# First feed-forward of a fused sequence block: the inner layer's first quarter as fp32 products, and GpSimd's weight preparation in another order

## Chip, cores and metric

One Trainium2 chip, a program on all 8 cores, each of which computes one of eight independent sequences with the same instructions. The metric is device microseconds of the slowest core. Within a core five engines run their own instruction lists and wait for each other by semaphores: TensorE (PE), VectorE (DVE), ScalarE (ACT), GpSimd (POOL) and SyncE (SP), which here only issues DMAs.

## What is computed

A macaron block on x of 8 x 1024 x 128: half a feed-forward, a mixer, and the same half feed-forward again (same weights).

```python
x = x + 0.5 * ffn(layernorm(x))        # FFN 1
x = x + mixer(layernorm(x))
x = x + 0.5 * ffn(layernorm(x))        # FFN 2

def ffn(x):                            # inner layer of 512 = 4 quarters of 128
    h = gelu(x @ ternary(W1).T + b1)
    return h @ ternary(W2).T + b2

def mixer(u):
    z = rmsnorm(u, pre_norm_w) @ in_proj_w.T           # 3 x 128 columns
    x2, x1, v = split(causal_conv3(z, short_w) + short_b)
    xv = x1 * v
    y = (long_conv(xv, h) + xv * D_skip) * x2          # h from poles and residues
    y = y @ out_proj_w.T + u
    zm = rmsnorm(y, post_norm_w)
    return y + (gelu(zm @ l1_w.T) * (zm @ l2_w.T)) @ l3_w.T
```

`ternary(w)` is -1, 0 or 1 by comparison with half the mean of |w|.

## The kernel before

A core holds its 1024 tokens as 8 tiles of 128 tokens in `xres` and works on blocks of two tiles (256 tokens): NB = 4 blocks. Block numbers n run from 0 to 3 in FFN 1 and from 4 to 7 in FFN 2. Every engine's list is written out by hand, in the order in which the code calls its helpers; an engine goes through its list strictly in order.

**A block of a feed-forward.** VectorE takes mean and variance (`stats`: L826, L832, L840), GpSimd raises the variance to the power -0.5 (`ffn1_root`, L1206, called a root below), VectorE normalises (`ffn_norm`, two instructions on L849), TensorE transposes (`ffn_transpose`, L340), ScalarE and VectorE split the result into an fp16 number and its fp16 rest (L646, L865), and `ffn_up` multiplies both by the ternary W1, which is exact in fp16 (L361, L362), for each of the four quarters f. ScalarE takes the Gelu (`ffn_gelu`). `ffn_down` (L364) adds up, for each of the two tiles, bias and four quarters in one bank. A quarter is multiplied in one of two ways. Split: h_hi and h_lo, its fp16 value and rest, by fp16 `w2` (`split_product`, L378 and L379). Wide: the fp32 `h32` by `w2_wide`, the same weights widened to fp32 (L391). Before, in FFN 1, quarters 2 and 3 (f >= NH = 2) are wide, quarter 0 is split by GpSimd (`hidden_lo` of GpSimd, L1219 and L1224) and quarter 1 by VectorE (`hidden_lo` of VectorE, L871 and L875). Where `one_gelu(n, f)` holds, ScalarE computes only h32 and the splitting engine makes h_hi by a copy; elsewhere ScalarE computes the Gelu twice, into h32 and into h_hi. In the trace w2 is called `w`, w2_wide `w_wide` and h32 `h`. `ffn_residual` (L881) adds the result to `xres`.

**Order of TensorE in FFN 1**: up(0), up(1), down(0), up(2), transposes of block 3, down(1), up(3), down(2) with the mixer's first transposes in it, down(3). Then the mixer's projections: `project_v`, `project_x1` and `project_x2` of each block, with `mix_transpose` (L340 on `xin`) of the next one between them. The three taps of the short convolution are products with shifted columns and the weights `wk` (tap times in_proj), again as fp16 parts `wk_hi` and `wk_lo`.

**GpSimd in that time** takes the roots and prepares weights, in the order of L1246 to L1292 (given below as lists): `wprime` (in_proj times norm weight), `wk` in two instructions (two taps, then one), `wk_hi`, `wk_lo` in two halves, `wx2_hi`, `wx2_lo`, and q's lower half (`q_parts[..., 1]`, L1285, `q_pairs` in the trace) for the long convolution. `link` makes GpSimd wait until its own previous instruction is through.

**The long convolution** uses three matrices in which blocks are laid by DMA: `v_mat`, `t_mat` (from a copy of the impulse in DRAM) and `q_mat` (from q_pairs, 8 DMAs). `t_mat` is first cleared by ScalarE, in 8 pieces (`clear_taps`, L635; pieces 2 to 7 behind the Gelus of FFN 1). SyncE issues the DMAs: q's first two, then the four of t_mat, then q's other six. TensorE reads t_mat from L522 on and q_mat from L535 on.

## Time and profile before

| what | us |
|---|---|
| three runs: median (lowest to highest) | 86.66 (86.16 to 86.67) |
| profiled execution: time of its own | 86.56 |
| its span on the slowest core (core 0) | 84.8 |
| spans of all cores | 82.3 to 84.8 |
| busy on core 0: TensorE / VectorE / ScalarE / GpSimd | 72.2 / 68.2 / 52.1 / 43.3 |
| VectorE busy in 12-16, 16-20, 20-24, 24-28, 28-32 us, of 4.00 each | 3.83, 3.93, 3.77, 3.93, 3.83 |
| GpSimd busy in the same stretches | 2.76, 2.76, 3.26, 3.92, 3.08 |
| TensorE busy in the same stretches | 1.45, 4.00, 3.27, 3.41, 3.64 |
| TensorE's granted clock on core 0, in the same stretches | 0.95, 0.63, 1.00, 1.00, 1.00 |

All times of rows are us from the start of the core's span. FFN 1 lies at about 4 to 28.6 us of core 0, the mixer behind it up to about 70, FFN 2 at the end. A busy TensorE overlaps its own products, since they are pipelined: the distance from one start to the next tells more than a product's duration. The profile is of one execution; core 0 is the slowest in it. Where the page says that an engine was idle before a row, it names what ended that.

### The profile page before, as it was taken

The numbers are of one execution on the slowest core, as the hardware profiler recorded it, in microseconds if no ns is written. First come the engines' busy times: TensorE is split into PE (matmuls) and PEld (weight loads), VectorE is DVE, ScalarE is ACT, GpSimd is POOL, SyncE is SP. The second block draws the span as 40 slices with busy tenths as digits, with TensorE's granted clock in tenths as the row PEclk, the third lists the DMA queues.
The fourth block names the chain that finished last, engine by engine and source line by source line (L and its number), as shares of the span: only waits on it lengthen the run. The fifth ranks groups of instructions, "written<-read, shape, count | busy, mean of one in ns | idle before, by whom it ended". The sixth has DMA issues, their size and how long they took to land.

```text
span 84.8 us, 2110 instructions; the slowest of 8 cores (82.3 to 84.8 us)
## 1 busy us (share of the span) xinstructions
PE 72.2 (85%) x760; PEld 60.7 (72%) x760; DVE 68.2 (80%) x213; ACT 52.1 (61%) x135; POOL 43.3 (51%) x67
## 2 busy tenths in 40 slices
PE   3866963797897989996999987999989999989970
PEld 2405632595786878895998946999979999668840
DVE  5955999999999993777995088779798988997770
ACT  3806866696689979649968010466451699956700
POOL 6671095858699969759200003582620306884800
PEclk9999999659999999999999975569999999999997
DMA  1979967100000100784100000000000000002203
GB/s 29 83 208 311 374 209 91 23 4 15 0 8 0 31 0 4 122 127 68 31 0 8 8 0 4 0 0 0 0 12 0 0 0 0 0 0 66 66 4 120
DMA packets 12678, 4.29 MB, mean 51 GB/s; under 512 B 10998, under 2 KB 11896, under 8 KB 12668
## 3 DMA queue, kind: packets, MB, share of 16 engines
q1 hardware_dynamic: 12660, 4.15, 21.4%
q8 instruction: 6, 0.10, 0.5%
q14 instruction: 4, 0.03, 0.1%
q10 hardware_dynamic: 8, 0.01, 0.1%
HBM read 3.07 MB, written 0.56 MB: 43 GB/s over the span
## 4 chain that ended last, share of the span: by engine, by line
PE 41%; DVE 37%; issue 9%; POOL 8%; ACT 2%; POOLq 0%; DVEq 0%; ACTq 0%
DVE xn L849 6%; DVE h_lo L875 5%; POOL rstd L1206 4%; DVE bn L826 4%; PE bank L511 4%; PE bank L547 4%; PE bank L583 3%; PE bank L340 3%; PE banks L522 3%; PE banks L535 3%; PE bank L420 3%; PE bank L421 3%; PE bank L424 3%; DVE quad_of L973 2%; DVE mv L832 2%
## 5 line engine op out<-in xcount | busy, mean ns | idle before, releaser
L1206 POOL TENSOR_TENSOR rstd<-var,mhalf 128x2 f32<-128x2 f32 x12 | 9.1, 754 | 17.6 <-DVE var L840 16.1
L1206 POOL TENSOR_TENSOR r_z<-z_ss,mhalf 128x2 f32<-128x2 f32 x4 | 2.9, 714 | 15.2 <-DVE sq L1098 10.4
L849 DVE TENSOR_SCALAR xn<-xres,mv,rstd 128x128 f32<-128x128 f32 x16 | 8.4, 564 | 1.1 <-POOL rstd L1206 0.8
L391 PE MATMUL bank<-w_wide,h 128*128 128x128 f32 x48 | 9.2, 304 | 0.0
L786 ACT ACTIVATE g<-bank 112x256 f32<-112x256 f32 x12 | 4.6, 382 | 7.0 <-PE bank L571 6.3
L361 PE MATMUL banks<-xnT_hi,w 128*128 128x256 f16 x24 | 6.9, 315 | 1.7 <-DVE xnT_lo L865 1.6
L378 PE MATMUL bank<-w,h_hi 128*128 128x128 f16 x40 | 7.2, 227 | 1.0 <-POOL h_lo L1224 0.6
L1224 POOL TENSOR_TENSOR h_lo<-h,h_hi 128x256 f16<-128x256 f32 x11 | 7.6, 694 | 0.4
L658 ACT ACTIVATE h<-banks,small_in 128x256 f32<-128x256 f32 x18 | 7.3, 478 | 0.3 <-PE banks L362 0.3
L460 PE MATMUL bank<-ones_h 128*128 128x256 f16 x29 | 6.3, 363 | 1.3 <-DVE ones_h L966 1.3
L569 PE MATMUL bank<-zT_hi,l_hi 128*112 128x256 f16 x24 | 7.2, 299 | 0.0
L571 PE MATMUL bank<-zT_hi,l_lo 128*112 128x256 f16 x24 | 7.1, 297 | 0.0
L570 PE MATMUL bank<-zT_lo,l_hi 128*112 128x256 f16 x24 | 7.1, 297 | 0.0
L391 PEld LDWEIGHTS bank<-w_wide,h 128*128 128x128 f32 x48 | 7.1, 203 | 0.1
L379 PE MATMUL bank<-w,h_lo 128*128 128x128 f16 x40 | 7.0, 224 | 0.0
L362 PE MATMUL banks<-xnT_lo,w 128*128 128x256 f16 x24 | 7.0, 319 | 0.0
L583 PE MATMUL bank<-mlpw,gg 112*128 112x128 f32 x48 | 6.1, 277 | 0.3 <-DVE gg L1121 0.3
L583 PEld LDWEIGHTS bank<-mlpw,gg 112*128 112x128 f32 x48 | 5.7, 192 | 0.5 <-DVE gg L1121 0.5
L875 DVE TENSOR_TENSOR h_lo<-h,h_hi 128x256 f16<-128x256 f32 x9 | 5.8, 645 | 0.1
L826 DVE BATCH_NORM_STATS2 bn<-xres 128x6 f32<-128x128 f32 x24 | 5.7, 278 | 0.2
L340 PE MATMUL bank<-ident,xn 128*128 128x128 f32 x16 | 3.8, 325 | 2.2 <-DVE xn L849 2.1
L646 ACT ACTIVATE xnT_hi<-bank 128x256 f16<-128x256 f32 x8 | 3.1, 382 | 4.1 <-PE bank L340 4.0
(170 smaller groups left out, 236.9 us busy)
## 6 DMA issues: line engine op xcount, KB each, us to landing
mlpw<-mlp_w SPq DMA_DIRECT2D x1, 592.0 KB, 7.5
mixw<-mix_w SPq DMA_DIRECT2D x1, 576.0 KB, 6.2
t_mat<-impulse_dram SPq DMA_DIRECT2D x4, 128.0 KB, 3.6
out<-xres SPq DMA_DIRECT2D x3, 128.0 KB, 1.8
xres<-x SPq DMA_DIRECT2D x2, 128.0 KB, 3.5
w_raw<-w1t SPq DMA_DIRECT2D x1, 256.0 KB, 4.8
w_raw<-w2t SPq DMA_DIRECT2D x1, 256.0 KB, 5.3
res_rows<-residue_rows SPq DMA_DIRECT2D x1, 256.0 KB, 5.5
```

The costliest lines, as they stand in the source:

```text
L378: pe.matmul(o, h_hi[:, n % 2, f, cut], w2[:, f, :], start=False, stop=False)
L391: pe.matmul(o, h32[:, n % 2, f, cut], w2_wide[:, f - NH, :], start=False, stop=False)
L569: pe.matmul(o, l12_hi[:, m, :], zT_hi[:, i % 2, :], start=True, stop=False)
L570: pe.matmul(o, l12_hi[:, m, :], zT_lo[:, i % 2, :], start=False, stop=False)
L571: last = pe.matmul(o, l12_lo[:, m, :], zT_hi[:, i % 2, :], start=False, stop=True)
L583: last = pe.matmul(o, gg[:, i, f, cut], l3[:, f, :], start=f == 0, stop=f == NG - 1)
L658: act.activation(h32[:, n % 2, f, :], ps, ACT.Gelu, bias=bias).then_inc(gelu_done, 1)
L826: last = dve.bn_stats(bn[:, which, t, :], xres[:, t, :])
L849: last = dve.tensor_scalar(dst[:, t, :], xres[:, tile, :], mv[:, which, tile, 0:1], rstd[:, which, tile:tile + 1], ALU.subtract, ALU.mult)
L875: dve.tensor_tensor(h_lo[:, n % 2, f, :], h32[:, n % 2, f, :], h_hi[:, n % 2, f, :], ALU.subtract)\
L1206: return pool.tensor_tensor(dst[:, at], src[:, at], mhalf[:, at], ALU.pow)
L1224: pool.tensor_tensor(h_lo[:, n % 2, f, :], h32[:, n % 2, f, :], h_hi[:, n % 2, f, :], ALU.subtract)\
```

## The change

In FFN 1 quarter 0 goes the wide way: `ffn_down` multiplies f = 0, 2 and 3 of blocks 0 to 3 in fp32, with one more widened block of weights (`w2_wide[:, 0, :]`), and only quarter 1 stays split. GpSimd's `hidden_lo` for quarter 0 of blocks 0 to 3 is gone, with its semaphore counts, and so is ScalarE's second Gelu for quarter 0 of blocks 1 and 2. FFN 2 keeps its ways. GpSimd's remaining list of that time is in another order, with q's lower half behind the last of the mixer's roots. SyncE issues all four DMAs of t_mat ahead of all eight of q_mat. The rows of VectorE are the same as before, in the same order.

GpSimd, from `wprime` to `wk_hi` (L1206 and L1198 are the roots, the first of them here that of block 2). Before:

```order
L1267 TENSOR_SCALAR wprime<-mixw,small_in 128x384
L1219 TENSOR_SCALAR h_hi<-h 128x256
L1206 TENSOR_TENSOR rstd<-var,mhalf 128x2
L1224 TENSOR_TENSOR h_lo<-h,h_hi 128x256
L1270 TENSOR_SCALAR w_wide<-w 128x256
L1259 TENSOR_TENSOR wk<-wprime,mixw 128x512
L1206 TENSOR_TENSOR rstd<-var,mhalf 128x2
L1224 TENSOR_TENSOR h_lo<-h,h_hi 128x256
L1259 TENSOR_TENSOR wk<-wprime,mixw 128x256
L1275 TENSOR_SCALAR wk_hi<-wk 128x768
```

Now:

```order
L1263 TENSOR_SCALAR wprime<-mixw,small_in 128x384
L1251 TENSOR_TENSOR wk<-wprime,mixw 128x512
L1198 TENSOR_TENSOR rstd<-var,mhalf 128x2
L1267 TENSOR_SCALAR w_wide<-w 128x256
L1268 TENSOR_SCALAR w_wide<-w 128x128
L1251 TENSOR_TENSOR wk<-wprime,mixw 128x256
L1198 TENSOR_TENSOR rstd<-var,mhalf 128x2
L1271 TENSOR_SCALAR wk_hi<-wk 128x768
```

h_hi and h_lo are gone, the two-tap wk stands ahead of the root of block 2, and w_wide is made in two instructions.

GpSimd behind that, from the mixer's first root to the post-norm weights (`mlpw`). Before:

```order
L1206 TENSOR_TENSOR rstd<-var,mhalf 128x2
L1224 TENSOR_TENSOR h_lo<-h,h_hi 128x256
L1279 TENSOR_TENSOR wk_lo<-wk,wk_hi 128x3x128
L1285 TENSOR_TENSOR q_pairs<-q_all,q_pairs 128x512
L1219 TENSOR_SCALAR h_hi<-h 128x256
L1224 TENSOR_TENSOR h_lo<-h,h_hi 128x256
L1279 TENSOR_TENSOR wk_lo<-wk,wk_hi 128x3x128
L1206 TENSOR_TENSOR rstd<-var,mhalf 128x2
L1289 TENSOR_SCALAR wx_hi<-wprime 128x128
L1290 TENSOR_TENSOR wx_lo<-wprime,wx_hi 128x128
L1206 TENSOR_TENSOR rstd<-var,mhalf 128x2 x2
L1295 TENSOR_SCALAR mlpw<-mlpw,small_in 128x672
```

Now:

```order
L1198 TENSOR_TENSOR rstd<-var,mhalf 128x2
L1260 TENSOR_TENSOR wk_lo<-wk,wk_hi 128x3x128 x2
L1198 TENSOR_TENSOR rstd<-var,mhalf 128x2
L1276 TENSOR_SCALAR wx_hi<-wprime 128x128
L1277 TENSOR_TENSOR wx_lo<-wprime,wx_hi 128x128
L1198 TENSOR_TENSOR rstd<-var,mhalf 128x2 x2
L1281 TENSOR_TENSOR q_pairs<-q_all,q_pairs 128x512
L1284 TENSOR_SCALAR mlpw<-mlpw,small_in 128x672
```

The two halves of wk_lo follow each other, and q_pairs stands behind all four of the mixer's roots.

TensorE, block 0's `ffn_down` (L340 and L334 are the transposes of block 2's xn). Before:

```order
L381 MATMUL bank<-b_rows,ones_h 128x128
L378 MATMUL bank<-w,h_hi 128x128
L379 MATMUL bank<-w,h_lo 128x128
L340 MATMUL bank<-ident,xn 128x128 x2
L391 MATMUL bank<-w_wide,h 128x128 x2
L378 MATMUL bank<-w,h_hi 128x128
L379 MATMUL bank<-w,h_lo 128x128
L381 MATMUL bank<-b_rows,ones_h 128x128
L378 MATMUL bank<-w,h_hi 128x128
L379 MATMUL bank<-w,h_lo 128x128
```

Now:

```order
L375 MATMUL bank<-b_rows,ones_h 128x128
L334 MATMUL bank<-ident,xn 128x128 x2
L383 MATMUL bank<-w_wide,h 128x128 x3
L372 MATMUL bank<-w,h_hi 128x128
L373 MATMUL bank<-w,h_lo 128x128
L375 MATMUL bank<-b_rows,ones_h 128x128
L383 MATMUL bank<-w_wide,h 128x128 x3
```

The transposes no longer stand behind quarter 0's split products; three fp32 products stand for each tile where two did.

```diff
--- before.py
+++ after.py
@@ -72,7 +72,7 @@
         mhalf = sb("mhalf", [P, TILES])
         sm = sb("small_in", [P, SMALL_COLS])
         w1s, w2s, below = sb("w1_raw", [P, FF]), sb("w2_raw", [P, FF]), sb("below", [P, 2, FF])
-        w1, w2, w2_wide = sb("w1", [P, FF], F16), sb("w2", [P, NF, D], F16), sb("w2_wide", [P, NW, D])
+        w1, w2, w2_wide = sb("w1", [P, FF], F16), sb("w2", [P, NF, D], F16), sb("w2_wide", [P, 1 + NW, D])
         b2_part, brow = sb("b2_part", [P, D], F16), sb("b2_rows", [P, D], F16)
         mixw = sb("mixw", [P, MIX_COLS])
         wprime, wk = sb("wprime", [P, 3 * D]), sb("wk", [P, K, 2 * D])
@@ -212,7 +212,7 @@
 
         def one_gelu(n, f):
 
-            return f >= NH or n in (0, NB - 1, 2 * NB - 1) or (n >= NB and f == 1)
+            return f != 1 and n < NB or f >= NH or n in (0, NB - 1, 2 * NB - 1) or (n >= NB and f == 1)
 
         def third_split(n):
 
@@ -306,24 +306,18 @@
                 sp.dma_start(v_mat[rq, :, q * S:(q + 1) * S], v_all[rq]).then_inc(v_placed, 16)
             sp.wait_ge(impulse_ready, 1)
             sp.dma_start(impulse_dram[:, :], impulse[:]).then_inc(impulse_stored, 16)
-            sp.wait_ge(q_zeroed, 1)
-            sp.wait_ge(q_ready, 1)
-
-            def place_q(h, quads):
-                for q in quads:
-                    rq = slice(h * HALF + q * S, h * HALF + (q + 1) * S)
-                    sp.dma_start(q_mat[rq, :, q * C:(q + 1) * C], q_pairs[rq]).then_inc(q_placed, 16)
-
-            place_q(0, range(QUADS // 2))
-
             sp.wait_ge(t_zeroed, ZERO_PIECES)
             sp.wait_ge(impulse_stored, 16)
             for q in range(QUADS):
                 rq = slice(q * C, (q + 1) * C)
                 src = bass.AP(impulse_dram, q * C * HW, [[1, C], [HW, C], [1, C]])
                 sp.dma_start(t_mat[rq, :, rq], src).then_inc(t_placed, 16)
-            place_q(0, range(QUADS // 2, QUADS))
-            place_q(1, range(QUADS))
+            sp.wait_ge(q_zeroed, 1)
+            sp.wait_ge(q_ready, 1)
+            for h in range(2):
+                for q in range(QUADS):
+                    rq = slice(h * HALF + q * S, h * HALF + (q + 1) * S)
+                    sp.dma_start(q_mat[rq, :, q * C:(q + 1) * C], q_pairs[rq]).then_inc(q_placed, 16)
 
             for i in range(NB):
 
@@ -382,17 +376,15 @@
 
                     late = third_split(n)
                     if n == 0:
-                        pe.wait_ge(pool_split, 1)
-                        split_product(0)
                         if between and t == 0:
                             between()
                         pe.wait_ge(w2_wide_ready, 1)
-                    for f in range(NH + late, NF):
-                        pe.matmul(o, h32[:, n % 2, f, cut], w2_wide[:, f - NH, :], start=False, stop=False)
+                    for f in ((NF - 1,) if late else (0, 2, 3)):
+                        pe.matmul(o, h32[:, n % 2, f, cut], w2_wide[:, f - 1 if f else 0, :], start=False, stop=False)
                     if n > NB and between and t == 0:
                         between()
-                    if n > 0:
-                        pe.wait_ge(pool_split, n + 1)
+                    if n >= NB:
+                        pe.wait_ge(pool_split, n - NB + 1)
                         split_product(0)
                     pe.wait_ge(dve_split, n + 1)
                     last = split_product(1, not late)
@@ -650,9 +642,9 @@
                 ps, bias = up_slot(n, f), b1[:, f:f + 1]
 
                 if n >= 2 and f == 0:
-                    act.wait_ge(pool_split, n - 1)
                     act.wait_ge(dve_split, n - 1)
                     if third_split(n - 2):
+                        act.wait_ge(pool_split, n - 1 - NB)
                         act.wait_ge(third_ready, n - 1 - NB)
                 if one_gelu(n, f):
                     act.activation(h32[:, n % 2, f, :], ps, ACT.Gelu, bias=bias).then_inc(gelu_done, 1)
@@ -1263,33 +1255,30 @@
             ffn1_root(1)
             bias_parts()
 
-            pool.wait_ge(mix_loaded, 16)
-            link(pool.tensor_scalar(wprime[:], wins, prew, 1.0, ALU.mult, ALU.mult))
-            hidden_lo(0, 0, lambda: ffn1_root(2))
-            pool.wait_ge(w2_ready, 1)
-            pool.tensor_scalar(w2_wide[:], w2[:, NH:NF, :], 1.0, 1.0, ALU.mult, ALU.mult).then_inc(w2_wide_ready, 1)
-            taps_in(slice(0, K - 1))
-            ffn1_root(3)
-            hidden_lo(1, 0)
-            link(taps_in(slice(K - 1, K)))
-            link(pool.tensor_scalar(wk_hi[:], wk[:], 1.0, 1.0, ALU.mult, ALU.mult))
-
             def taps_lo(part):
                 at = slice(part * D, (part + 1) * D)
                 pool.tensor_tensor(wk_lo[:, :, at], wk[:, :, at], wk_hi[:, :, at], ALU.subtract).then_inc(wk_ready, 1)
 
+            pool.wait_ge(mix_loaded, 16)
+            link(pool.tensor_scalar(wprime[:], wins, prew, 1.0, ALU.mult, ALU.mult))
+            taps_in(slice(0, K - 1))
+            ffn1_root(2)
+            pool.wait_ge(w2_ready, 1)
+            pool.tensor_scalar(w2_wide[:, 1:, :], w2[:, NH:NF, :], 1.0, 1.0, ALU.mult, ALU.mult)
+            pool.tensor_scalar(w2_wide[:, 0, :], w2[:, 0, :], 1.0, 1.0, ALU.mult, ALU.mult).then_inc(w2_wide_ready, 1)
+            link(taps_in(slice(K - 1, K)))
+            ffn1_root(3)
+            link(pool.tensor_scalar(wk_hi[:], wk[:], 1.0, 1.0, ALU.mult, ALU.mult))
             mix_root(0)
-            hidden_lo(2, 0)
             taps_lo(1)
-            pool.wait_ge(q_hi, 1)
-            pool.tensor_tensor(q_parts[:, :, :, 1], q_all[:, :, :], q_parts[:, :, :, 0], ALU.subtract).then_inc(q_ready, 1)
-            hidden_lo(3, 0)
             taps_lo(0)
             mix_root(1)
             link(pool.tensor_scalar(wx2_hi[:], wprime[:, 0:D], 1.0, 1.0, ALU.mult, ALU.mult))
             pool.tensor_tensor(wx2_lo[:], wprime[:, 0:D], wx2_hi[:], ALU.subtract).then_inc(wx2_ready, 1)
             mix_root(2)
             mix_root(3)
+            pool.wait_ge(q_hi, 1)
+            pool.tensor_tensor(q_parts[:, :, :, 1], q_all[:, :, :], q_parts[:, :, :, 0], ALU.subtract).then_inc(q_ready, 1)
 
             pool.wait_ge(mlp_loaded, 16)
             link(pool.tensor_scalar(l12s, l12s, postw, 1.0, ALU.mult, ALU.mult))
```

## Rows read from the trace of the kernel before

**Rows 1.** Table of cores, cores 1 and 2: span, mean granted clock of TensorE.
```profile
core 1: 82.3 us, clock 1.000
core 2: 83.7 us, clock 1.000
```

**Rows 2.** Timeline, TensorE of core 0: start, duration (us), row, idle before it.
```profile
21.46 0.44 PE L340 MATMUL bank<-ident,xn 128*128 128x128 f32 x2 [0.73 <-DVE xn L849]
...
21.94 0.66 PE L391 MATMUL bank<-w_wide,h 128*128 128x128 f32 x4
22.44 0.22 PE L378 MATMUL bank<-w,h_hi 128*128 128x128 f16 x1
...
22.55 0.22 PE L378 MATMUL bank<-w,h_hi 128*128 128x128 f16 x1
...
27.62 0.23 PE L378 MATMUL bank<-w,h_hi 128*128 128x128 f16 x1 [0.58 <-POOL h_lo L1224]
...
30.14 0.44 PE L340 MATMUL bank<-ident,xin 128*128 128x128 f32 x2 [0.36 <-DVE xin L849]
```

**Rows 3.** Chain of waits, core 1: start, duration (us), engine, tile, line.
```profile
28.65 0.44 PE bank L340 x2
```

**Rows 4.** Chain of waits, core 2.
```profile
29.83 0.44 PE bank L340 x2
```

**Rows 5.** Timeline, VectorE of core 0.
```profile
12.93 0.74 DVE L904 SCALAR_TENSOR_TENSOR w<-w_raw,thresh,below 128x512 f16<-128x512 f32 x1
...
15.84 1.06 DVE L849 TENSOR_SCALAR xn<-xres,mv,rstd 128x128 f32<-128x128 f32 x2
16.81 1.52 DVE L875 TENSOR_TENSOR h_lo<-h,h_hi 128x256 f16<-128x256 f32 x1
...
19.64 0.42 DVE L875 TENSOR_TENSOR h_lo<-h,h_hi 128x256 f16<-128x256 f32 x1
20.03 1.37 DVE L849 TENSOR_SCALAR xn<-xres,mv,rstd 128x128 f32<-128x128 f32 x2
...
23.98 1.23 DVE L849 TENSOR_SCALAR xin<-xres,mv,rstd 128x128 f32<-128x128 f32 x2
...
25.53 0.98 DVE L871 CAST h_hi<-h 128x256 f16<-128x256 f32 x1
...
29.39 0.70 DVE L849 TENSOR_SCALAR xin<-xres,mv,rstd 128x128 f32<-128x128 f32 x2
```

**Rows 6.** Timeline, GpSimd of core 0.
```profile
13.02 0.92 POOL L1219 TENSOR_SCALAR h_hi<-h 128x256 f16<-128x256 f32 x1
...
15.77 0.67 POOL L1224 TENSOR_TENSOR h_lo<-h,h_hi 128x256 f16<-128x256 f32 x1
16.41 0.40 POOL L1270 TENSOR_SCALAR w_wide<-w 128x256 f32<-128x256 f16 x1
16.78 1.27 POOL L1259 TENSOR_TENSOR wk<-wprime,mixw 128x512 f32<-128x512 f32 x1
...
20.60 0.72 POOL L1259 TENSOR_TENSOR wk<-wprime,mixw 128x256 f32<-128x256 f32 x1
21.41 0.83 POOL L1275 TENSOR_SCALAR wk_hi<-wk 128x768 f16<-128x768 f32 x1
...
24.20 0.93 POOL L1279 TENSOR_TENSOR wk_lo<-wk,wk_hi 128x384 f16<-128x384 f32 x1
25.07 1.29 POOL L1285 TENSOR_TENSOR q_pairs<-q_all,q_pairs 128x512 f16<-128x512 f32 x1
```

**Rows 7.** Timeline, GpSimd of core 7.
```profile
13.58 0.40 POOL L1219 TENSOR_SCALAR h_hi<-h 128x256 f16<-128x256 f32 x1
```

**Rows 8.** Timeline, ScalarE of core 0.
```profile
29.82 0.47 ACT L680 ACTIVATE vt<-bank,small_in 128x256 f32<-128x256 f32 x1
```

**Rows 9.** Timeline, SyncE's queue of core 0: start, time over which they are issued.
```profile
35.88 4.58 SPq L315 DMA_DIRECT2D q_mat<-q_pairs  x6
```

**Rows 10.** Chain of waits, core 0.
```profile
46.30 2.28 PE banks L535 x96
```

## Prediction

> **What bounds the kernel now.** I read the table of cores first [rows 1]: the eight cores do the same work on a sequence each and end within 82.3 to 84.8 us, so what moves the time is a stage that all share. The change touches the first feed-forward and the preparation of weights beside it, so I read the three engines of that stretch (12 to 30 us) in order of time and looked for idle time in front of their rows. VectorE has next to none: it is busy 3.77 to 3.93 of each 4 us from 12 to 32 us (the table above), and none of its long rows, to which I come below, has an idle mark. TensorE has several, each ended by VectorE or GpSimd: 0.73 us before the transposes of the fourth block (21.46), 0.58 before the products of the last block's first quarter (27.62, ended by GpSimd's h_lo), 0.36 before the transposes of xin (30.14) [rows 2]. From 30.14 on TensorE's rows follow each other up to 39.07, and the chain of waits goes through them. So the stage is bound by VectorE, and its end is the moment at which xin's second block reaches TensorE, 30.14 us.
>
> Is an earlier 30.14 worth as much at the end? Cores 1 and 2, both at a granted clock of 1.000, answer it: the same row stands at 28.65 on core 1 and at 29.83 on core 2, 1.18 us apart [rows 3, 4], and their spans are 1.4 us apart [rows 1]. What is won before that row arrives whole.
>
> Why VectorE is slow there is read by laying its rows beside GpSimd's. The same form of instruction takes two times. The subtraction h_lo takes 0.42 at 19.64 and 1.52 at 16.81, when GpSimd's wk product runs from 16.78 to 18.05. A pair of normalisations takes 0.70 at 29.39 (itself slightly held), but 1.06 at 15.84 (GpSimd's h_lo and w_wide beside it), 1.37 at 20.03 (h_lo, then wk) and 1.23 at 23.98 (wk_lo). The copy h_hi takes 0.98 at 25.53, beside q's lower half, which ends at 26.36 [rows 5, 6]. Each of the long rows ends 0.1 to 0.3 us behind the end of a GpSimd row: VectorE waits for GpSimd's instruction to finish. By how much these rows exceed the short ones: 1.10 for h_lo; 0.36, 0.67 and 0.53 for the pairs against 0.70; 0.73 for the copy, taking 0.25 as its free time from the 0.42 of a subtraction on the same 256 columns as an upper bound and the excess then as at least 0.56. Together 3.2 to 3.4 us of the stage are such stalls.
>
> **GpSimd's removed work and new order.** Four h_lo (0.67 each) and two h_hi leave it, q's lower half (1.29) moves behind the last root, one small widening comes in. VectorE's own list is row for row the same. I walk its rows through the new order on core 0.
> - The two-tap product wk (1.27) now stands ahead of the third root. It is issued at 13.02, where h_hi stood; that h_hi took 0.92 instead of the 0.40 that core 7 shows [rows 6, 7], since VectorE's ternary w (12.93 to 13.67) was running. So wk starts about 0.5 late and ends near 14.75. The root needs the variance, which VectorE gives at 15.01: hidden, with 0.3 us to spare. On core 7, where the mixer's weights come late and h_hi starts at 13.58 [rows 7], wk would end at 14.8 instead of h_hi's 13.98, and the root is 0.8 late. That core has more than a microsecond of lead over core 0 at this place, so it costs the slowest core nothing.
> - Third root at 15.10 as before. Behind it h_lo (0.67) and w_wide (0.40) give way to w_wide (0.40) and a smaller widening (at most 0.40; I take 0.3). The pair of xn ends at 16.53 instead of 16.90: 0.35 us.
> - h_lo at VectorE then meets only the one-tap wk (0.72, ending at 17.15) instead of the two-tap one ending at 18.05: 0.9 us earlier in all, including the 0.35.
> - The fourth root comes 0.85 earlier. The pair xn(3) meets wk_hi (0.83) alone instead of h_lo and wk (1.37 us of GpSimd): it ends near 20.35 instead of 21.40, 1.0 us earlier.
> - From there GpSimd has root, two wk_lo (0.93 each) in a row, and then nothing until the next variance: xin's first pair still meets a wk_lo, but the copy h_hi (0.98) and the subtraction behind it meet nothing, since q's half is gone. Another 0.7 us, so that VectorE by itself would be 1.7 to 1.9 us earlier at xin(1).
>
> **TensorE's added work.** A product in fp32 takes 0.25 us (21.94 to 22.44 holds two), the pair of fp16 products that it replaces 0.11 (22.44 to 22.55) [rows 2]. Eight of them: 8 x 0.14 = 1.1 us more on TensorE from 17 to 28.6 us. On core 0 the first two are at half clock (granted 0.5 there), some 0.2 more. This is what eats part of the above. Against it stand the idle times, 0.73 + 0.58 + 0.36 = 1.67 us [rows 2]; the 0.58 goes in any case, since no product of this stage waits for GpSimd's split any longer. TensorE's list on core 0: second half of ffn_down(0) ends 0.2 later than before (19.9), the four up products end at 20.8, and xn(3) is there at 20.35. So the transposes start at 20.85, 0.6 earlier, bound by TensorE now. ffn_down(1) takes 1.84 instead of 1.56 and ends at 23.1 (0.35 earlier), up to 23.95, ffn_down(2) with the transposes of xin(0) to 26.1, ffn_down(3) to 27.9, instead of 28.64. The nine products of project_v end at 29.05, where xin(1) is long ready (28.3): the row of 30.14 moves to 29.05. **Core 0 gains 1.1 us.** On cores 2, 5 and 6, whose clock was full, the transposes follow xn(3) directly (TensorE is there at 19.2): 1.1 us earlier, and the same walk gives 1.4 to 1.5 at the 30.14 row.
>
> **ScalarE.** Two Gelus of 0.47 go. It has 0.1 us in hand at copy_v, which starts at 29.82 [rows 8] right when v is done; before it stand a table load and clearings of t_mat that begin once the last Gelu of the stage is through. Those Gelus start with the up products of the last block, 0.35 us (core 0) to 0.85 us earlier. So ScalarE comes to copy_v at about 29.35 on core 0, where v is done at 29.1: 0.25 us late, but the next product that asks for it is project_v(1) 1.3 us on. It costs nothing there; if each later clearing pushed on, the gain would be capped at about 0.6.
>
> **The DMAs.** t_mat goes out with its zeroing as before; q_mat's two early transfers now stand behind it. The six that stood there end their issue at 40.46 [rows 9], at 0.6 to 0.76 each; two more add 1.5, less the 1.0 by which the zeroing comes earlier: last issue near 41.0, landed 2.8 us after (the median of the six) at the latest, 43.8. The first product that reads q_mat starts at 46.30 [rows 10], 45.2 in the new time. Hidden, with 1.4 us to spare. q's half itself (1.29, less without VectorE beside it) lies before the post-norm weights; GpSimd reaches them at 31.9 against 32.20.
>
> **The sum.** Core 0's profiled execution is 86.56 us with a span of 84.8, so 1.8 us lie around it; the median of the three runs is 86.66. Core 0 loses 1.1, the other late cores up to 1.5, and which core is slowest will change with who gets a half clock in the mixer's second half (core 0 had it). I take 1.2: 86.6 - 1.2 = **85.4 us**.
>
> The row of VectorE held by GpSimd shows it first; the Trainium skill's page SBUF — State Buffer, section Who interferes with whom, says that a two-port VectorE instruction, or one with two inputs in SBUF, and a GpSimd instruction exclude each other for a whole instruction, and that the order of issue decides who waits. The trace agrees (h_lo 1.52 against 0.42). By that rule another outcome is possible, which the second rival works out from rows.
>
> **Rivals.** (1) *The stage stays bound elsewhere and half is lost*: ScalarE's clearings or an unlucky meeting of h_lo(2) with the first wk_lo (0.93 held) push the row of 30.14 back by 0.5 us. For it: ScalarE's 0.1 us in hand. Against: TensorE, not VectorE, is late there. It gives 85.4 + 0.5 = 85.9. (2) *The hold turns round*: wk at 13.02 comes before the ternary w at 12.93. Then w ends 1.2 us late, the variance, the third root and all behind it too, and the gain of 1.1 to 1.2 is gone: 86.6. The rows are 0.09 apart, but the 0.92 of h_hi says that VectorE was ahead at this place. (3) *TensorE becomes the bound for good, slower*: its gaps are not slack but turn-around time of a loop through four engines, which every block needs. Then eight dearer products add 1.1, only GpSimd's 0.58 goes: 86.6 + 0.5 = 87.1, 87.3 with the half clock. It decides where VectorE's stalls do not shorten the loop; against it, the 0.73 gap ends with xn, the very row that was held 0.67 too long. (4) *More*: the clock spares the slowest core, or VectorE's 1.7 to 1.9 shows whole: 84.9.
>
> **How the numbers follow.** Forecast (85.2 to 85.65) 0.54; half gain 0.20; more 0.13; nothing 0.06; slower 0.07. The range that leaves out the last two and the thin ends is **84.8 to 86.2**. One per cent, 0.87 us, is about what can be told from no change here: faster by more than that means below 85.8. The forecast and "more" give 0.67, and a little of the half gain: faster 0.69, same 0.24, slower 0.07.
>
> **What the changed profile would show.** If right: VectorE's h_lo behind xn(2) at about 1.1 instead of 1.52, the xn(3) pair below 1.1, the copy h_hi at 0.25; no wait of TensorE on GpSimd's h_lo in this stage; xin's second transposes at 29.1 (a core that starts like core 0) with no idle time before them. Wrong if w (ternary) takes over 1.5 us, if a third root stands later than 15.1 on the slowest core, if copy_v keeps project_v(1) waiting, or if TensorE waits before its first q_mat product.

## The result, and the profile after

The changed kernel takes **85.62 us** (median of 4 runs, 85.04 to 85.84) against 86.66 us for the kernel before, run beside it (4 runs, 86.16 to 86.95): a ratio of 0.9881, with a 95% interval from 0.9836 to 0.9926, or 1.0 us less. The profiled execution is one of 85.76 us, and core 7 is its slowest. A second timing of the same kernel, in a later batch, gave 0.9927 [0.9881, 0.9974], 0.6 us less. The two intervals overlap. Both lie below 1, so the gain is clear of noise; its size is known only to some tenths of a microsecond. The ratios leave out executions in which the cores of one die ran slower than the others.

The table of cores after, which answers to [rows 1]:

```profile
core 3: 81.6 us, clock 1.000
...
core 7: 83.9 us, clock 1.000
```

VectorE of core 7 (start, duration, row, idle time before it). These rows answer to [rows 5]:

```profile
14.09 0.74 DVE L896 SCALAR_TENSOR_TENSOR w<-w_raw,thresh,below 128x512 f16<-128x512 f32 x1
...
16.99 0.69 DVE L841 TENSOR_SCALAR xn<-xres,mv,rstd 128x128 f32<-128x128 f32 x2
17.59 0.97 DVE L867 TENSOR_TENSOR h_lo<-h,h_hi 128x256 f16<-128x256 f32 x1
...
20.34 1.11 DVE L841 TENSOR_SCALAR xn<-xres,mv,rstd 128x128 f32<-128x128 f32 x2
21.80 0.42 DVE L873 SCALAR_TENSOR_TENSOR xres<-bank,xres 128x256 f32<-128x256 f32 x1 [0.36 <-PE bank L373]
...
25.01 1.20 DVE L841 TENSOR_SCALAR xin<-xres,mv,rstd 128x128 f32<-128x128 f32 x2
...
26.52 0.27 DVE L863 CAST h_hi<-h 128x256 f16<-128x256 f32 x1
```

The long rows are shorter, in the order of [rows 5]: the pair of xn(2) 0.69 instead of 1.06, h_lo 0.97 instead of 1.52, the pair of xn(3) 1.11 instead of 1.37, the copy h_hi 0.27 instead of 0.98. The pair of xin(0) stays (1.20 and 1.23). And VectorE now waits for TensorE's `ffn_down` (0.36 at 21.80), which says who is late in this stage.

GpSimd of core 7, which answers to [rows 6, 7]:

```profile
11.66 1.22 POOL L1198 TENSOR_TENSOR rstd<-var,mhalf 128x2 f32<-128x2 f32 x1 [4.72 <-DVE var L832]
...
14.17 1.78 POOL L1251 TENSOR_TENSOR wk<-wprime,mixw 128x512 f32<-128x512 f32 x1
16.25 0.71 POOL L1198 TENSOR_TENSOR rstd<-var,mhalf 128x2 f32<-128x2 f32 x1 [0.29 <-DVE var L832]
...
17.56 0.72 POOL L1251 TENSOR_TENSOR wk<-wprime,mixw 128x256 f32<-128x256 f32 x1
...
20.29 0.83 POOL L1271 TENSOR_SCALAR wk_hi<-wk 128x768 f16<-128x768 f32 x1
...
24.06 2.06 POOL L1260 TENSOR_TENSOR wk_lo<-wk,wk_hi 128x384 f16<-128x384 f32 x2
```

The two-tap wk comes at 14.17, is held itself by the ternary w of VectorE (1.78 instead of 1.27), and ends at 15.95, 0.3 us before the root, which waits for the variance. h_lo (17.59) meets only the one-tap wk that ends at 18.28, the pair of xn(3) meets wk_hi, and the copy h_hi at 26.52 meets nothing.

TensorE of core 7, which answers to [rows 2]:

```profile
16.55 0.39 PE L355 MATMUL banks<-xnT_hi,w 128*128 128x256 f16 x1 [0.99 <-DVE xnT_lo L857]
16.73 0.42 PE L356 MATMUL banks<-xnT_lo,w 128*128 128x256 f16 x1
16.95 0.42 PE L355 MATMUL banks<-xnT_hi,w 128*128 128x256 f16 x1
...
18.76 1.49 PE L383 MATMUL bank<-w_wide,h 128*128 128x128 f32 x6
...
20.36 1.29 PE L383 MATMUL bank<-w_wide,h 128*128 128x128 f32 x6
...
22.47 0.38 PE L334 MATMUL bank<-ident,xn 128*128 128x128 f32 x2
...
22.75 0.89 PE L383 MATMUL bank<-w_wide,h 128*128 128x128 f32 x6
...
30.20 0.38 PE L334 MATMUL bank<-ident,xin 128*128 128x128 f32 x2
```

(x6 stands for three fp32 products: each is recorded twice.) The 0.73 us before the transposes of xn(3), the 0.58 on GpSimd's h_lo and the 0.36 before xin's second transposes [rows 2] are all gone: behind 16.55 and up to 30.20 no row has an idle mark, and on the other seven cores none has from 19 us up to the same row. TensorE is the late engine here. Part of that time it runs at half pace: at 16.7 its 256-column products start 0.21 us apart, at 22 us 0.11 apart, and the same fp32 group takes 1.49, then 1.29, then 0.89 us. The granted clock in the profile reads full in both stretches:

```profile
16.00:21.00 5.00, 4.45 (x23) 3.90 (x24) 4.76 (x18) 3.94 (x10) 3.45 (x6) 1.00 0.10 15
21.00:26.00 5.00, 5.00 (x49) 4.79 (x49) 4.02 (x14) 3.21 (x9) 2.73 (x4) 1.00 0.02 5
```

(stretches of core 7; PEclk is the third number from the right). By the spacing of its rows TensorE is at 1.2 GHz in most of the first stretch and at 2.4 in the second from 21.6 on: 256 columns in 0.21 and 0.11 us. Ahead of the slow rows stand idle times, here 1.0 us at 14.23 and 0.99 at 16.55. The Trainium skill's page TensorE: Matmul & The Clock Gate, section Seeing it yourself, warns that clock events in a trace have been unreliable on trn2. This trace agrees: 1.00 stands beside 0.21 us and beside 0.11 us.

Core 3, which had waited longer ahead of the same products (1.49 us, up to 14.97), came to full pace earlier:

```profile
17.18 1.25 PE L383 MATMUL bank<-w_wide,h 128*128 128x128 f32 x6
...
18.44 0.89 PE L383 MATMUL bank<-w_wide,h 128*128 128x128 f32 x6
```

**A measure for all the runs.** Two rows enclose the changed work: the start of the second root (11.66 above) and xin's second transposes (30.20 above). Below, "stretch" is the time between them, taken on each core. "Held rows" is the sum of six VectorE rows (median of the cores): the pairs of xn(2), xn(3) and xin(0), h_lo behind xn(2), the copy h_hi behind xin(0), and the h_lo behind that copy. "Gain" is one less the ratio, times the median of the kernel before in that batch (86.66, 86.19, 86.53 or 86.28 us).

```
kernel                              held  stretch  longest  ratio [95%]             gain
before                              6.66   19.58    19.65
changed                             4.65   18.13    18.58   0.9881 [0.9836, 0.9926]  1.03
changed, again                      4.66   18.13    19.19   0.9927 [0.9881, 0.9974]  0.63
fp32 quarter only                   6.50   19.40    19.67   0.9987 [0.9953, 1.0021]  0.11
q's half last only                  6.23   19.23    19.28   0.9988 [0.9951, 1.0025]  0.10
changed + spare GpSimd work         5.81   19.04    19.36   0.9973 [0.9942, 1.0005]  0.23
changed, quarter 0 left out         5.05   17.60    18.04   0.9868 [0.9824, 0.9912]  1.14
changed, q's half between           5.39   18.54    19.33   0.9945 [0.9899, 0.9992]  0.48
changed, wk behind                  5.81   18.71    18.93   0.9924 [0.9881, 0.9967]  0.66
changed + ones-products             4.72   17.82    18.32   0.9821 [0.9764, 0.9877]  1.55
the same, again                     4.72   17.82    17.88   0.9801 [0.9757, 0.9844]  1.72
before + ones-products              6.66   19.60    19.79   0.9984 [0.9950, 1.0019]  0.14
changed + ones-products, wk apart   4.05   17.06    17.21   0.9745 [0.9702, 0.9788]  2.20
```

Behind the stretch little moves in these two profiles: from xin's second transposes to the first product that reads `v_mat` it is 9.93 us before and 10.00 after (medians), and from there to the end 43.95 and 44.10.

### The profile page after: what moved, and what is told of

It reads as the page before. It is cut to its first block, busy times and chain, and to the rows that moved or that the text cites. A ratio compares the mean times of both kernels' runs of the same rounds, so it can differ in the third digit from the quotient of the medians.

```text
span 83.9 us, 2103 instructions; the slowest of 8 cores (81.6 to 83.9 us)
## 1 busy us (share of the span) xinstructions
PE 71.2 (85%) x760; PEld 60.2 (72%) x760; DVE 66.6 (79%) x213; ACT 51.2 (61%) x133; POOL 40.5 (48%) x62
## 4 chain that ended last, share of the span: by engine, by line
PE 53%; DVE 19%; issue 10%; POOL 8%; DMA 4%; ACT 4%; POOLq 0%; DVEq 0%; ACTq 0%
PE bank L383 9%; DMA xres<-x 4%; PE bank L503 4%; PE bank L575 4%; PE bank L334 3%; POOL rstd L1198 3%; PE banks L355 3%; PE banks L514 3%; PE bank L413 3%; PE bank L412 3%; PE bank L416 3%; DVE bn L818 3%; PE banks L527 3%; PE banks L356 3%; POOL r_z L1198 3%
## 5 line engine op out<-in xcount | busy, mean ns | idle before, releaser
L1198 POOL TENSOR_TENSOR rstd<-var,mhalf 128x2 f32<-128x2 f32 x12 | 9.2, 763 | 21.6 <-DVE var L832 16.4
L383 PE MATMUL bank<-w_wide,h 128*128 128x128 f32 x64 | 11.6, 309 | 0.0
L1198 POOL TENSOR_TENSOR r_z<-z_ss,mhalf 128x2 f32<-128x2 f32 x4 | 2.9, 714 | 14.8 <-DVE sq L1090 10.2
L650 ACT ACTIVATE h<-banks,small_in 128x256 f32<-128x256 f32 x20 | 8.3, 480 | 2.5 <-PE banks L356 2.5
L383 PEld LDWEIGHTS bank<-w_wide,h 128*128 128x128 f32 x64 | 9.5, 214 | 0.1
L841 DVE TENSOR_SCALAR xn<-xres,mv,rstd 128x128 f32<-128x128 f32 x16 | 7.2, 492 | 1.2 <-POOL rstd L1198 0.8
L372 PE MATMUL bank<-w,h_hi 128*128 128x128 f16 x32 | 5.9, 224 | 0.5 <-DVE h_lo L867 0.4
L373 PE MATMUL bank<-w,h_lo 128*128 128x128 f16 x32 | 5.9, 222 | 0.0
L867 DVE TENSOR_TENSOR h_lo<-h,h_hi 128x256 f16<-128x256 f32 x9 | 5.1, 572 | 0.4 <-ACT h_hi L653 0.3
L412 PE MATMUL bank<-xinT_hi,wk_hi 128*128 128x256 f16 (+1 forms) x24 | 5.4, 266 | 0.0
L413 PE MATMUL bank<-xinT_hi,wk_lo 128*128 128x256 f16 (+1 forms) x24 | 5.4, 265 | 0.0
L1113 DVE TENSOR_TENSOR gg<-bank,g 112x256 f32<-112x256 f32 x12 | 4.9, 417 | 0.6 <-ACT g L778 0.4
```

The lines of the kernel that those rows point to most:

```text
L383: pe.matmul(o, h32[:, n % 2, f, cut], w2_wide[:, f - 1 if f else 0, :], start=False, stop=False)
L412: pe.matmul(o, wk_hi[:, k, wc], xinT_hi[:, at.start + k:at.stop + k], start=k == 0, stop=False)
L413: pe.matmul(o, wk_lo[:, k, wc], xinT_hi[:, at.start + k:at.stop + k], start=False, stop=False)
L650: act.activation(h32[:, n % 2, f, :], ps, ACT.Gelu, bias=bias).then_inc(gelu_done, 1)
L841: last = dve.tensor_scalar(dst[:, t, :], xres[:, tile, :], mv[:, which, tile, 0:1], rstd[:, which, tile:tile + 1], ALU.subtract, ALU.mult)
L1198: return pool.tensor_tensor(dst[:, at], src[:, at], mhalf[:, at], ALU.pow)
```

## The experiments

**One part alone: the fp32 quarter.** GpSimd's other work and SyncE's list are in the old order. (The diffs are against the changed kernel where nothing else is said.)

```diff
...
-            taps_in(slice(0, K - 1))
             ffn1_root(2)
...
-            link(taps_in(slice(K - 1, K)))
+            taps_in(slice(0, K - 1))
             ffn1_root(3)
+            link(taps_in(slice(K - 1, K)))
...
             taps_lo(1)
+            pool.wait_ge(q_hi, 1)
+            pool.tensor_tensor(q_parts[:, :, :, 1], q_all[:, :, :], q_parts[:, :, :, 0], ALU.subtract).then_inc(q_ready, 1)
             taps_lo(0)
...
-            pool.wait_ge(q_hi, 1)
-            pool.tensor_tensor(q_parts[:, :, :, 1], q_all[:, :, :], q_parts[:, :, :, 0], ALU.subtract).then_inc(q_ready, 1)
...
```

> The first quarter as fp32 products alone; GpSimd's remaining work and SyncE's DMAs keep the old order (two-tap wk behind w_wide, q's lower half between the two wk_lo). Theory (TensorE is the bound of this stage once GpSimd's splits are gone, and has 0.5 to 1.0 us of slack over VectorE): the old order adds stalls of about 0.5 us at h_lo behind xn(2) and 0.7 us at the copy h_hi of block 3 to VectorE, which TensorE hides mostly; ratio to before 0.988 to 0.993. Rival (the new order brings the gain): dearer products are not paid for, ratio 0.998 to 1.005.

Measured: 86.15 us against 86.19, 0.9987 [0.9953, 1.0021]: the rival's value, not the theory's. The profile says why. VectorE of core 0:

```profile
15.86 1.52 DVE L873 TENSOR_TENSOR h_lo<-h,h_hi 128x256 f16<-128x256 f32 x1
...
19.09 1.66 DVE L847 TENSOR_SCALAR xn<-xres,mv,rstd 128x128 f32<-128x128 f32 x2
...
23.54 1.59 DVE L847 TENSOR_SCALAR xin<-xres,mv,rstd 128x128 f32<-128x128 f32 x2
...
25.45 0.62 DVE L869 CAST h_hi<-h 128x256 f16<-128x256 f32 x1
```

GpSimd of the same core:

```profile
15.83 1.27 POOL L1257 TENSOR_TENSOR wk<-wprime,mixw 128x512 f32<-128x512 f32 x1
...
19.03 0.72 POOL L1257 TENSOR_TENSOR wk<-wprime,mixw 128x256 f32<-128x256 f32 x1
19.84 0.83 POOL L1277 TENSOR_SCALAR wk_hi<-wk 128x768 f16<-128x768 f32 x1
...
23.78 1.27 POOL L1281 TENSOR_TENSOR q_pairs<-q_all,q_pairs 128x512 f16<-128x512 f32 x1
```

GpSimd's h_lo are gone, and what stood behind them has moved up into the same VectorE rows: h_lo still meets the two-tap wk (1.52, as before), the pair of xn(3) meets wk and wk_hi and takes 1.66 where it took 1.37, the pair of xin meets a wk_lo and q's half and takes 1.59 where it took 1.23. Six held rows sum to 6.50 against 6.66, and the stretch is 0.18 shorter. Less work on GpSimd is worth almost nothing to VectorE by itself here; what counts is which instruction stands beside which. The same run bounds what else the dearer quarter brings: TensorE's lost wait for GpSimd's h_lo and ScalarE's two Gelus less are together worth no more than that 0.18 while VectorE's holds stand.

**One part alone: q's half last, t_mat's DMAs first.** The quarter stays split (against the kernel before).

```diff
...
-            pool.wait_ge(q_hi, 1)
-            pool.tensor_tensor(q_parts[:, :, :, 1], q_all[:, :, :], q_parts[:, :, :, 0], ALU.subtract).then_inc(q_ready, 1)
             hidden_lo(3, 0)
             taps_lo(0)
...
             mix_root(3)
+            pool.wait_ge(q_hi, 1)
+            pool.tensor_tensor(q_parts[:, :, :, 1], q_all[:, :, :], q_parts[:, :, :, 0], ALU.subtract).then_inc(q_ready, 1)
...
```

> Only q's lower half moves behind the last of the mixer's roots, and SyncE issues t_mat's DMAs ahead of q_mat's; quarter 0 is still split by GpSimd. Theory: the copy h_hi of block 3 falls from 0.98 to about 0.25 us and GpSimd's h_lo of block 3 comes over 1 us earlier, so that TensorE no longer waits 0.58 us for it; the row of xin's second transposes comes 0.6 to 0.9 us earlier, ratio 0.990 to 0.993. Rival: another wait takes its place, since xin's second pair follows the residual of block 2, ratio above 0.997.

Measured: 86.02 us, 0.9988 [0.9951, 1.0025]. VectorE of core 0:

```profile
24.77 0.27 DVE L865 CAST h_hi<-h 128x256 f16<-128x256 f32 x1
25.07 0.78 DVE L869 TENSOR_TENSOR h_lo<-h,h_hi 128x256 f16<-128x256 f32 x1
```

The copy is free (0.27 instead of 0.98), but GpSimd's next instruction moves up and holds the h_lo behind it (0.78 instead of 0.50). The stretch gives 0.35 us of the 0.6 to 0.9 expected, and the ratio is the rival's: another hold takes the place of the first. The two parts alone give 0.18 + 0.35 us of stretch, the whole change 1.45. The two parts together, with wk in the old order, are a run further down ("the two-tap wk back behind w_wide"): 0.87. So the new place of wk brings the other 0.58, and the parts are worth more together than apart.

**The whole change with GpSimd's work put back.** Two copies and four subtractions of 128x256 on data that nobody reads stand where the h_hi and h_lo stood; TensorE, ScalarE and the orders are those of the changed kernel.

```diff
...
             taps_in(slice(0, K - 1))
+            spare_hi(0)
             ffn1_root(2)
+            spare_lo(1)
...
             ffn1_root(3)
+            spare_lo(2)
...
             mix_root(0)
+            spare_lo(3)
             taps_lo(1)
+            spare_hi(4)
+            spare_lo(5)
             taps_lo(0)
...
```

> The changed kernel with GpSimd's two copies and four subtractions put back as work on data that nobody reads (256 columns each, at the old places, waited for by nobody). It computes nothing more. Theory (VectorE was bound by GpSimd's instructions, now TensorE is): VectorE's rows at xn(2), h_lo and xn(3) get 0.3 to 1.1 us longer in all, roughly TensorE's slack; 0.1 to 0.5 us slower than the changed kernel, ratio to before 0.989 to 0.995. Rival (the gain was the removal of the holds alone): all of it goes, ratio 0.998 or more.

Measured: 85.89 us, 0.9973 [0.9942, 1.0005], between the values of theory and rival. The held rows are back at 5.81 (on core 0 the pair of xn(3) takes 1.49 and the h_lo behind the copy 1.02), and with them go 0.9 of the 1.45 us. TensorE's and ScalarE's lists are those of the changed kernel, so this 0.9 comes through GpSimd's instructions alone. What remains, 0.54 of stretch, stands beside held rows that are still 0.85 shorter than before.

**TensorE's part.** Quarter 0's fp32 products of blocks 0 to 3 are left out, so that part of the first feed-forward's sum is not computed: 8 x 0.25 = 2.0 us of TensorE's work.

```diff
-                    for f in ((NF - 1,) if late else (0, 2, 3)):
+                    for f in ((NF - 1,) if late else (2, 3)):
```

> The changed kernel without the products of the first quarter in the first feed-forward: that quarter of the sum is left out of blocks 0 to 3. TensorE has eight fp32 products less, 8 x 0.25 = 2.0 us, more where it runs at half pace. Theory (TensorE is the bound of the stage now, VectorE 0.5 to 1.0 us behind it): 0.9 to 1.5 us faster than the changed kernel, ratio to before 0.970 to 0.978, and TensorE waits for xn(3) again. Rival (VectorE is still the bound): less than 0.3 us faster than the changed kernel, ratio 0.985 to 0.988.

Measured: 85.06 us, 0.9868 [0.9824, 0.9912], and a stretch of 17.60 against 18.13. 2.0 us less work give 0.5 of stretch, less than the theory's 0.9 to 1.5 us and more than the rival's 0.3; the ratio is in the rival's range and can't be told from the changed kernel's. TensorE of core 0 then waits for VectorE again:

```profile
23.82 0.44 PE L334 MATMUL bank<-ident,xin 128*128 128x128 f32 x2 [0.19 <-DVE xin L841]
...
27.54 0.44 PE L334 MATMUL bank<-ident,xin 128*128 128x128 f32 x2 [0.29 <-DVE xin L841]
```

VectorE stands close behind TensorE, closer than expected: its pair of xin now takes 1.57 instead of 1.20 (median), and in the changed kernel two engines bound the stage within about half a microsecond.

**The changed kernel again.** It was timed a second time in the next batch, as its yardstick.

> The changed kernel as it is, so that the others of this call have it on the same chip. Ratio to before 0.984 to 0.993; from the second root of the first feed-forward to xin's second transposes a median over the cores of 18.1 us (19.6 before).

Measured: 85.74 us, 0.9927 [0.9881, 0.9974]. The median stretch is the same 18.13, the longest is 19.19 where it was 18.58.

**The order undone, one step in each run.** Both diffs are against the changed kernel. First q's half back between the two wk_lo:

```diff
...
             taps_lo(1)
+            pool.wait_ge(q_hi, 1)
+            pool.tensor_tensor(q_parts[:, :, :, 1], q_all[:, :, :], q_parts[:, :, :, 0], ALU.subtract).then_inc(q_ready, 1)
             taps_lo(0)
...
-            pool.wait_ge(q_hi, 1)
-            pool.tensor_tensor(q_parts[:, :, :, 1], q_all[:, :, :], q_parts[:, :, :, 0], ALU.subtract).then_inc(q_ready, 1)
...
```

> The changed kernel with q's lower half back between the two wk_lo on GpSimd; the DMAs of q stay behind t_mat. Theory (an instruction of VectorE waits for the GpSimd instruction it meets): xin's first pair meets 1.27 instead of 0.93 us and the copy h_hi of block 3 is held by the second wk_lo for 0.3 to 0.6 us; both lie before the residual of block 2 and xin(1), where VectorE has almost nothing in hand; the stretch from the second root to xin's second transposes is 0.5 to 0.9 us longer, ratio to before 0.990 to 0.997. Rival (TensorE hides it): below 0.2 us longer.

Measured: 85.99 us, 0.9945 [0.9899, 0.9992]. The pair of xin takes 1.56 instead of 1.20 and the copy 0.62 instead of 0.27 (medians): 0.7 us held, 0.4 of it in the stretch, where 0.5 to 0.9 was expected.

Then, with q's half last again, the two-tap wk back behind w_wide:

```diff
...
-            taps_in(slice(0, K - 1))
             ffn1_root(2)
...
-            link(taps_in(slice(K - 1, K)))
+            taps_in(slice(0, K - 1))
             ffn1_root(3)
+            link(taps_in(slice(K - 1, K)))
...
```

> The changed kernel with the two-tap wk back behind the root of block 2 and w_wide, and the one-tap wk behind the root of block 3. Theory: h_lo of block 0 takes 1.5 instead of 0.97 us, the root of block 3 comes 0.5 later, and xn(3) meets wk and wk_hi one after the other (1.6 instead of 1.1 us), so the transposes of block 3 come 0.5 to 0.6 us later; the stretch from the second root to xin's second transposes is 0.4 to 0.7 us longer. Rival (TensorE is the bound and hides it): below 0.2 us longer.

Measured: 85.64 us, 0.9924 [0.9881, 0.9967]. h_lo takes 1.52 again and the pair of xn(3) 1.66: 1.16 us held in all, 0.58 of it in the stretch. Against the changed kernel of the same batch (0.9927) neither step can be told apart in the time; both are seen in the rows.

**TensorE kept busy ahead of the feed-forward.** The kernel has some products of all-ones tiles, whose result nobody reads, before its real work. Ten more are added around the transposes of block 1.

```diff
+            keep_warm(ps_x2, 5)
             ffn_transpose(1)
-            keep_warm(ps_x2, 3)
+            keep_warm(ps_x2, 8)
```

> The changed kernel with ten more products of ones on TensorE in its two idle times before the up products of block 1 (5 ahead of the transposes of block 1, 8 instead of 3 behind them). They write a bank that nobody reads yet. Theory (the half pace of TensorE from about 11 to 21 us, 0.21 instead of 0.11 us per 256 columns, follows from its idle times): the pace doubles before the first ffn_down, whose two tiles take 2.7 instead of 3.4 us, and the stretch to xin's second transposes falls by 0.2 to 0.6 us; ratio to before 0.980 to 0.988. Rival (the pace doesn't depend on them, or the dummies only stand in the way): no change or up to 0.3 us longer.

Measured: 84.65 us, 0.9821 [0.9764, 0.9877], 1.1 us less than the changed kernel of the same batch (85.74). It was timed a second time in the next batch.

> The changed kernel with ten more products of ones once more, for a second value beside the other two of this call: ratio to before 0.979 to 0.986, the first ffn_down's two tiles 2.5 us on every core.

Measured: 84.35 us, 0.9801 [0.9757, 0.9844]. TensorE of core 7 in the first of the two:

```profile
13.14 1.04 PE L452 MATMUL bank<-ones_h 128*128 128x256 f16 x8
14.91 0.28 PE L355 MATMUL banks<-xnT_hi,w 128*128 128x256 f16 x1 [0.73 <-DVE xnT_lo L858]
15.03 0.27 PE L356 MATMUL banks<-xnT_lo,w 128*128 128x256 f16 x1
15.13 0.27 PE L355 MATMUL banks<-xnT_hi,w 128*128 128x256 f16 x1
...
16.37 0.83 PE L383 MATMUL bank<-w_wide,h 128*128 128x128 f32 x6
17.21 0.89 PE L383 MATMUL bank<-w_wide,h 128*128 128x128 f32 x6
...
19.86 0.44 PE L334 MATMUL bank<-ident,xn 128*128 128x128 f32 x2 [0.54 <-DVE xn L842]
```

The products of block 1 now start 0.11 us apart instead of 0.21, the first fp32 group of `ffn_down` takes 0.83 instead of 1.49 (0.83 on all eight cores, in both profiles), and before xn(3)'s transposes TensorE waits for VectorE again. VectorE's held rows are as in the changed kernel (4.72 and 4.65), so what went is TensorE's slow start: 0.31 us in the median stretch, and the longest comes from 18.58 and 19.19 down to 18.32 and 17.88. Over all the executions that the ratios use, the mean core gains 0.5 us by the ten products, and the slowest core, which stood 1.1 us above the mean one, now stands 0.7 to 0.8 above it.

The same ten products in the kernel before:

```diff
+            keep_warm(ps_x2, 5)
             ffn_transpose(1)
-            keep_warm(ps_x2, 3)
+            keep_warm(ps_x2, 8)
```

> The kernel before with the same ten more products of ones on TensorE. Theory (in the kernel before VectorE, held by GpSimd, sets the stage, and TensorE's pace does not): the first ffn_down is quicker, but the transposes of block 3 still follow xn(3); the stretch from the second root to xin's second transposes stays within 0.2 us of 19.6, ratio to before 0.996 to 1.002. Rival (the products of ones are worth 0.9 us by themselves, in any kernel): ratio 0.987 to 0.992.

Measured: 85.91 us against 86.28, 0.9984 [0.9950, 1.0019], with the stretch unchanged (19.60 and 19.58). TensorE of core 0 has its fp32 groups at full pace and still waits for xn(3):

```profile
17.96 0.61 PE L391 MATMUL bank<-w_wide,h 128*128 128x128 f32 x4
...
22.21 0.44 PE L340 MATMUL bank<-ident,xn 128*128 128x128 f32 x2 [0.74 <-DVE xn L850]
```

There VectorE is the late engine and a faster TensorE is worth nothing that can be measured. This separates the two bounds: before, VectorE held by GpSimd; after, TensorE at its pace, with VectorE close behind.

**The rest of the holds.** The one-tap wk and wk_hi are kept back until the last xn is normalised (against the changed kernel with the ten products).

```diff
...
-            link(taps_in(slice(K - 1, K)))
             ffn1_root(3)
+            pool.wait_ge(ffn_normed, NB)
+            link(taps_in(slice(K - 1, K)))
...
```

> The changed kernel with the ten more products of ones, and GpSimd's one-tap wk and wk_hi behind the root of block 3 and held back until VectorE is through with xn(3). Theory: h_lo of block 0 falls from 0.97 to 0.42 us and the xn(3) pair from 1.1 to 0.6; TensorE waits about 0.7 us for xn(3) in the version with more products, so its transposes of block 3 come about 0.7 us earlier; the stretch falls from 17.8 to 17.1 to 17.3 us, ratio to before 0.972 to 0.978. Rival (wk_hi comes late and what is behind it on GpSimd holds VectorE or TensorE instead): the stretch stays at 17.6 or more.

Measured: **83.92 us** (6 runs, 83.64 to 84.34), 0.9745 [0.9702, 0.9788], the fastest of all. VectorE of core 0:

```profile
16.81 0.41 DVE L868 TENSOR_TENSOR h_lo<-h,h_hi 128x256 f16<-128x256 f32 x1
...
18.93 0.60 DVE L842 TENSOR_SCALAR xn<-xres,mv,rstd 128x128 f32<-128x128 f32 x2
...
22.34 1.65 DVE L842 TENSOR_SCALAR xin<-xres,mv,rstd 128x128 f32<-128x128 f32 x2
```

GpSimd of core 0:

```profile
19.61 0.73 POOL L1252 TENSOR_TENSOR wk<-wprime,mixw 128x256 f32<-128x256 f32 x1 [0.72 <-DVE xn L842]
...
22.11 1.78 POOL L1261 TENSOR_TENSOR wk_lo<-wk,wk_hi 128x384 f16<-128x384 f32 x2
```

GpSimd now idles 0.72 us, and h_lo and the pair of xn(3) take their free 0.41 and 0.60. Some comes back: the pair of xin now meets both wk_lo, 1.65 instead of 1.20. All in all the held rows fall by 0.67 us and the stretch by 0.76; the time by 0.4 us against the ten products alone in the same batch (84.35, 83.94 to 84.90).

## Why the prediction was right, and where it was not

**The bound and its cause: right.** In five kernels the stretch follows the held rows within 0.2 us: against the kernel before they are 0.16 us shorter and the stretch 0.18 (fp32 only), 0.43 and 0.35 (q only), 0.85 and 0.87 (wk behind), 1.94 and 1.76 (ten products), 2.61 and 2.52 (wk apart). In three it gains less than they do: 0.85 and 0.54 (spare work), 1.27 and 1.04 (q's half between), 2.01 and 1.45 (the changed kernel), where ten products bring 0.31 back, so that this much is TensorE's. Without quarter 0 it gains more, 1.61 and 1.98: VectorE's waits for `ffn_down` go too. The order of GpSimd's instructions acts on the stretch through VectorE's rows, as the prediction put it. It expected VectorE by itself 1.7 to 1.9 us earlier, and the held rows fell by 2.01. The Trainium skill's page SBUF — State Buffer, section Who interferes with whom, lets the earlier of the two block the other for a whole instruction; both directions are in the rows, h_lo 1.52 for 0.42 and wk 1.78 for 1.27.

**GpSimd's walk: right row by row, within 0.15 us.** Predicted and measured on the slowest core: the pair of xn(2) 0.35 shorter, 0.37; h_lo about 1.1, 0.97; the pair of xn(3) below 1.1, 1.11; the copy 0.25, 0.27; the pair of xin still held, 1.20; ternary w not above 1.5, 0.74; wk done 0.3 before the root, 0.30. The hold did not turn round: the ternary w takes 0.74 on seven of the eight cores, and 1.07 on core 1, where two cores had 1.07 and 1.10 before. So the second rival is out. One sign of being wrong came up, taken by the clock: the third root stands at 16.25 on core 7, later than 15.1. It is this core's late start, 1.16 us behind core 0 of the profile before; from the second root to the third it is 4.59 here and 4.60 there.

**TensorE as the new bound: right, with its pace misread.** No idle time stands before xin's second transposes, and leaving the eight products out gives 0.5 us of stretch. The third rival (its gaps are turn-around time and not slack) is out: all three gaps closed. What the step got wrong is the pace. It took cores 2, 5 and 6 as cores "whose clock was full" from the granted clock. In the kernel before, core 6 has a granted 1.000 and runs at half pace (its line in the table of cores, and its rows):

```profile
core 6: 84.0 us, clock 1.000
...
17.98 1.06 PE L391 MATMUL bank<-w_wide,h 128*128 128x128 f32 x4
...
21.78 0.38 PE L340 MATMUL bank<-ident,xn 128*128 128x128 f32 x2
```

Its fp32 group takes 1.06 where the same group takes 0.61 at full pace (kernel before with the ten products), and there is no idle mark before xn(3)'s transposes: TensorE was not there ahead of xn(3), on core 5 neither. So the 1.4 to 1.5 us that these cores did gain (1.48 and 1.56 of stretch on cores 5 and 6) is the right number by a path that they do not have. On core 7 the fp32 rows of the first `ffn_down` take 1.0 us more than at full pace (1.49 and 1.29 against 0.89 twice), a third of it on the added products, and the up products ahead of them take twice their time as well. The prediction had 0.2 us for all this, on core 0 alone. That its walk still ends at the right place is luck: counted from the second root, as on core 0 before, core 7's row of xin's second transposes comes at 29.04, forecast 29.05. On the way xn(3)'s transposes come 0.46 later than forecast (21.31 for 20.85), and the stage behind them takes 0.47 less: 0.25 of it up to the end of `ffn_down(1)`, 0.16 in the nine products of project_v.

**The step from the stretch to the time: the size was off.** The forecast gives core 0 a gain of 1.1 and the others 1.4 to 1.5; the median stretch gained 1.45, as forecast for the other cores, and the longest 1.07 (0.46 in the second profile), and the time gained 1.03 (0.63). Two things lie between.

The first is that the cores drift apart. Before, seven cores have a stretch of 19.44 to 19.65 (the eighth 19.09). After, TensorE's pace differs from core to core, and the stretch spreads from 17.70 to 18.58 and from 17.75 to 19.19. Over all the executions that the ratio of the second timing uses (10, and 19 of the kernel before), the mean core gains 0.95 us and the slowest 0.78, so the spread costs 0.2. The ten products take this away.

The second is that the rest of the core does not pass the whole gain on. "What is won before that row arrives whole" was the prediction's step. The mean stretch gained 1.37 and 1.25 in the two profiles, the mean core 0.95 over the executions; in nine of the eleven comparisons behind the first, this one included, the mean core gains 0.1 to 0.4 less than the mean stretch of the profile. Behind xin's second transposes the two profiles show 0.07 + 0.15 us more (medians). The rest of this difference stays open. Taken from 86.66, the second timing is 86.0, next to the 85.9 of the first rival, but not by its means: no idle mark of TensorE stands behind ScalarE's clearings, and VectorE's h_lo of block 2 takes its free 0.43 on core 7 (24.04).

In all twelve comparisons the gain lies within 0.3 us of what the longest stretch lost, except in the run without quarter 0 (1.61 lost, 1.14 gained; from xin's second transposes to `v_mat` it takes 0.28 longer). That is a match of numbers and no cause: the intervals of the gains reach 0.3 to 0.5 us to either side, the core with the longest stretch is the slowest in only 4 of the 13 profiles, and in 7 of them the slowest is the core whose second root came last, as core 7 here.

**ScalarE and the DMAs: right.** ScalarE's copy_v, late by 0.3 us, delays nothing; the eight transfers of q_mat go out from 36.07 on, and TensorE takes its first product of it without a wait. SyncE's queue of core 7:

```profile
36.07 6.82 SPq L320 DMA_DIRECT2D q_mat<-q_pairs  x8
```

The chain of waits of core 7:

```profile
45.96 0.45 PE bank L452 x4
46.41 2.28 PE banks L527 x95
```

The last is issued at 42.9, not at 41.0 as the prediction had it: this core's second root stands at 11.66 where the median of the cores is 10.66, ahead of anything that was changed, and the eight take 0.85 each instead of 0.6 to 0.76 (6.82 us over eight). The cover held.

**My own theory before the parts were run** was that TensorE would hide the old order, so that the fp32 quarter alone would give 0.7 to 1.2%. It gave 0.13% [-0.21, 0.47]: VectorE's holds are not hidden, and they hardly shrink with GpSimd's work alone.

## What to carry to other kernels

Where VectorE and GpSimd exclude each other, taking work from GpSimd can give next to nothing by itself (0.16 us of held rows here), because the next instruction moves into the gap, and a new order needs the gap (with the work put back, 0.9 of 1.45 us are lost again); lay the two engines' rows side by side, sum what each VectorE row takes over its free time, and then place or even delay GpSimd's instructions (a wait of 0.72 us on GpSimd shortened the stage by 0.76). The time of eight cores is that of the slowest, so ask whether the engine that binds next runs at the same pace on all of them, and average over many executions before you explain some tenths of a microsecond. Read TensorE's pace from the spacing of its rows, and try a few unread products ahead of a stage only where TensorE is the late engine: the same ten products gave 1.1 us in one kernel (84.65 against 85.74) and nothing measurable in the other.
